# One written table orders a transformer layer; the key copies go ahead of the kind rows

## The chip, the cores and the metric

The kernel runs on the 8 cores of one Trainium2 chip. Each core takes one sequence of 256 positions with all the weights, and the cores exchange nothing. The metric is the device time in microseconds (us) of the slowest core: before the change it is 278.93 us, the median of three runs (278.4, 278.93 and 290.34).

The engines are TensorE (PE, and PEld for its weight loads), VectorE (DVE), ScalarE (ACT), GpSimd (POOL) and SyncE (SP), which here issues every DMA. The engines run apart and meet only at semaphores.

## The reference

One decoder layer in three blocks, each on a layer norm of the running sum x (8 x 256 x 256, float32):

```python
x = x + attn(layernorm(x))       # 16 query heads of 128, 4 key heads, window of 64
x = x + xattn(layernorm(x), ctx) # 16 heads of 16; 1344 text keys and 257 image keys,
                                 # each kind with its own weights, norm and softmax; outputs added
x = x + ffn(layernorm(x))        # router, 8 experts of width 256, the best 2 of each row
```

In the second block q and k pass through an RMS norm, and the sum of the text and image attention goes through an output projection. In the third the gates of the two best experts are scaled to sum to one, and each expert is `silu(x @ Wg) * (x @ Wu) @ Wd`.

## The kernel before, in words

The whole program is one list of steps, `SCHEDULE`. Each engine walks through the same list and emits its own part of each step. So one list sets the order on all five engines, and a step's place matters to an engine only against the other steps in which that engine has a part. Bank numbers of the accumulation memory (8 banks) are dealt out by `bank_uses` in the order of the list.

Steps that the prediction speaks of, in the order of the work:

- `kv.t`, `sq.t`, `ct.j`: keys and values of context tile t (13 tiles, in 7 chunks j), the squares of the keys, transposes of the context. `ak`, `aq`, `vt`: keys, queries, values of the first attention. `kr.0` and `kr.1` (POOL) turn the sums of squares of tiles 0 to 5 and 6 to 12 into inverse roots; `sc.j` (DVE) scales the keys with them, `kt.j` transposes them, and `ks.j` and `kp.j` split each key into three bfloat16 parts in the tile `kp`. The last `kp.6` on POOL completes the semaphore `k_split`.
- First attention in eight pieces i: `s.i` scores, `e.i` exponentials, `n.i` norm, `t.i` transpose, `v.i` times values. `o.t.p` is the output projection of row tile t, in four parts; row tile 1 needs the pieces 4 to 7.
- `kd.g` (SP): seven DMAs each that copy the split keys of head group g from `kp` into the big tile `KS` (28 in all; the profile shows `KS` as ks_made and ks_wq, since it lies on earlier tiles).
- `krow` (SP): two DMAs that write the **kind rows**, two rows at the foot of each half of `KS` that say whether a key is text or image. Their source `kind` is a view of the tile `qparts`.
- `x1`, `xa`, `xT`, `q`, `qsq`, `qr`, `qx` of row tile 0 or 1: second layer norm, query projection, its RMS norm, its split into bfloat16 parts in `qparts`, and its move into `QS`. Since `qr.0` overwrites the bytes of `kind`, DVE waits at `qr.0` for the kind rows to have landed (`kind_rows`, line 1098).
- Four phases of the second attention (two halves of the heads by two row tiles). `mx.ph.h.c` computes the scores of head h of phase ph for one of four chunks of keys and takes their maximum (DVE from the accumulation memory, or an ACT copy and one `hm` on DVE). `mred.ph` and `mpost.ph` bring the maxima into a row of `QS` by a DMA on SP. Then 13 steps `st` (scores, exponentials on ACT) and `pv` (times values) per phase. The `mx` of the next phase run between the `st` and `pv` of this one. `st.0` waits for `mpost.0` and for the kind rows.
- `oev`, `otr`, `atr`, `oproj`, `ln3`, `cT`, `router`, `gates`: end of the block, third layer norm, router. `wd.e` loads expert e, `ws.e` splits its weights (POOL, for the last two ACT as well), `g`, `ht`, `d`, `sum` are the experts' products.

Before the change the list is put together by functions: a table `FRONT`, a class `Context` that feeds in the key work, dictionaries with offsets for what goes behind which step.

Of the kernel before, what the change touches and what calls it, by code (L numbers as in the profile page):

```python
# [133 lines left out]

class Context:

    def __init__(self):
        self.made, self.squared = 0, 0
        self.after = [(6, g) for g in ([("kr", 0)], [], [("sc", 0)], [("kt", 0), ("sc", 1), ("ks", 0)],
                                       [("kp", 0), ("kt", 1), ("sc", 2), ("ks", 1)], [("kp", 1), ("kt", 2), ("ks", 2)])]
        self.after += [(13, g) for g in ([("kr", 1), ("kp", 2)], [], [("sc", 3)], [("kt", 3), ("sc", 4)],
                                         [("ks", 3), ("kt", 4), ("sc", 5)], [("ks", 4), ("kt", 5), ("kp", 3), ("sc", 6)],
                                         [("ks", 5), ("kt", 6), ("kp", 4)], [("ks", 6), ("kp", 5)],
                                         [("kp", 6), ("krow",)] + [("kd", g) for g in range(NG)])]

    def product(self):

        t = self.made
        self.made += 1
        j, i = chunk_of(t)
        last = t + 1 == CHUNKS[j][1]
        return [("kv", t)] + self.squares(t) + ([("ct", j + 2)] if last and j + 2 < NCH else [])

    def squares(self, until):
        out = [("sq", t) for t in range(self.squared, until)]  # L160
        self.squared = until
        return out

    def next(self):

        if not self.after or self.after[0][0] > self.made:
            return []
        need, group = self.after.pop(0)
        return (self.squares(need) if self.squared < need else []) + group


def schedule():

    context = Context()
    ev = [("ln",), ("ct", 0)] + context.product() + [("xt",), ("ct", 1)]
    for e, keys in FRONT:
        for _ in range(keys):
            ev += context.product()
        ev += [e] + context.next()


    early = maxima(0)

    def some(n):
        return [early.pop(0) for _ in range(min(n, len(early)))]

    behind = {3: [("o", 0, 0), ("o", 0, 1)], 4: [("o", 0, 2), ("o", 0, 3), ("x1", 0)], 5: [("xa", 0), ("xT", 0)], 6: [("q", 0), ("qsq", 0)],
              7: [("qr", 0)]}
    for i in range(-2, NSTEP):
        ev += [("n", i)] if i >= 0 else []  # L190
        ev += [("s", i + 2)] if i + 2 < NSTEP else []
        ev += [("v", i - 1)] if i == 4 else []
        ev += [("e", i + 1)] if 0 <= i + 1 < NSTEP else []
        ev += [("t", i)] if i >= 0 else []
        ev += [("v", i - 1)] if i >= 1 and i != 4 else []
        ev += context.next() + behind.get(i, [])
    while context.after:
        ev += context.next()
    ev += [("o", 1, 0), ("o", 1, 1), ("v", NSTEP - 1), ("qx", 0, 0), ("qx", 0, 1)]
    ev += [("o", 1, 2), ("qx", 0, 2), ("qx", 0, 3)] + some(8) + [("o", 1, 3)] + some(4) + [("x1", 1)]  # L200
    ev += some(5) + [("xa", 1)] + some(2) + [("xT", 1)] + some(2) + [("q", 1), ("qsq", 1)]
    ev += some(len(early)) + [("mred", 0), ("mpost", 0), ("qr", 1), ("wd", 0), ("wd", 1), ("wrd",), ("xb", 0), ("xb", 1)]


    mid = {s: [] for s in range(XSTEP)}
    end = {s: [] for s in range(XSTEP + 1)}
    for ph in range(1, NPH):
        s0, s1 = max(0, KT_TILES * (ph - 1) - 3), KT_TILES * ph - 3
        units = maxima(ph)
        for i, e in enumerate(units):  # L210
            at, part = divmod(i * (s1 - s0) * 3 // len(units), 3)
            (mid if part == 0 else end)[s0 + at].append(e)
        end[s1 - 1] += [("mred", ph)]
        end[s1] += [("mpost", ph)]
    for at, steps in ((2, [("qx", 1, 0), ("qx", 1, 1)]), (4, [("qx", 1, 2), ("qx", 1, 3)])):
        end[at] += steps
    for ph in range(NPH - 1):
        mid[KT_TILES * (ph + 1) + 2] += [("otr", ph)]
    for at, steps in ((29, [("wr",)]), (30, [("atr", 0)]), (32, [("oproj", 0)]), (33, [("ln3", 0)]), (35, [("cT", 0)]),
                      (37, [("router", 0)]), (38, [("gates", 0)])):  # L220
        end[at] += steps
    for e, at in ((0, 9), (1, 17), (2, 25), (3, 33), (4, 40), (5, 45)):
        end[at] += [("ws", e), ("wd", e + W_RAW)]
    mid[XSTEP - 1] += [("g", 0)]
    for s in range(XSTEP):
        ev += [("st", s)] + mid[s]
        if s:
            ev += [("pv", s - 1)]
        if s and s % KT_TILES == 0:
            ev += [("oev", s // KT_TILES - 1)]  # L230
        ev += end[s]
    ev += [("g", 1), ("pv", XSTEP - 1), ("oev", NPH - 1), ("ws", 6), ("otr", NPH - 1), ("ht", 0)]

    chain = {2: [("atr", 1), ("ws", 7)], 3: [("oproj", 1)], 4: [("ln3", 1)], 5: [("cT", 1)], 6: [("router", 1)], 7: [("gates", 1)]}
    for u in range(2, NU + 2):
        ev += [("g", u)] if u < NU else []
        ev += chain.get(u, [])
        ev += [("ht", u - 1)] if u <= NU else []
        ev += [("d",) + UNITS[u - 2][::-1]]
        ev += [("sum", UNITS[u - 2][1])] if UNITS[u - 2][0] == E - 1 else []  # L240
    return ev
# [1074 lines left out]
```

## Time and profile before

| what | value |
|---|---|
| median of three runs | 278.93 us |
| the profiled execution's own time | 279.25 us |
| span of its slowest core (core 2) | 277.4 us |
| spans of the eight cores | 274.9 to 277.4 us |
| mean granted TensorE clock of the cores | 0.968 to 0.98 |
| TensorE busy | 232.5 us, 84% of the span |
| VectorE busy | 156.3 us, 56% |
| ScalarE busy | 136.4 us, 49% |
| GpSimd busy | 65.5 us, 24% |

Read it by stages. Up to about 66 us TensorE is busy nearly all the time with the projections. From there to 115 us the first attention hands over between the engines. To 139 us the maxima of the first phase run with VectorE ahead. From 139 to 232 us the four phases run with TensorE as the fullest engine, and from 232 us on the experts. A mean over the span hides these differences, so the rows below are for single stretches.

### The profile page before, as it was taken

To read this page: it belongs to the slowest core of one execution; us is meant where nothing else is said; L and a number is where in the kernel's file an instruction comes from. 1 tells how busy PE (TensorE), PEld (TensorE's weight loads), DVE (VectorE), ACT (ScalarE), POOL (GpSimd) and SP (SyncE) were. 2 spreads that over 40 slices of the span, in tenths; PEclk is the share of its full clock that TensorE was granted. 3 is DMA by queue.
4 is the path that set the end of the run, shared out by engine and by line. 5 is a ranking of instruction groups with operands and counts; after the bars stand their busy time and mean duration, and the time that the engine had idled before them with its cause. 6 is when DMAs were issued, how large, how long until landed. Compare 5 with 4: busy or idle time off the path is not lost.

```text
span 277.4 us, 5570 instructions; the slowest of 8 cores (274.9 to 277.4 us)
## 1 busy us (share of the span) xinstructions
PE 232.5 (84%) x2185; PEld 164.8 (59%) x2188; DVE 156.3 (56%) x381; ACT 136.4 (49%) x284; POOL 65.5 (24%) x89
## 2 busy tenths in 40 slices
PE   1688999998798966877198999999979997977995
PEld 1256656567687745532055566666646775866884
DVE  0513238543873355298765977987886604465332
ACT  3021422374983243545248558658557886434221
POOL 6000330035131022024039800000704902800000
PEclk9999999999999999999669999999999999999999
DMA  4889992000001799999373021021030340000000
GB/s 121 174 251 220 285 313 68 1 1 2 0 0 26 120 130 129 127 130 142 50 232 113 5 65 54 2 74 45 4 113 4 94 138 0 2 0 0 21 0 19
DMA packets 18791, 22.71 MB, mean 82 GB/s; under 512 B 2411, under 2 KB 15404, under 8 KB 18766
## 3 DMA queue, kind: packets, MB, share of 16 engines
q1 hardware_dynamic: 18766, 22.37, 37.2%
q8 instruction: 17, 0.28, 0.5%
q14 instruction: 8, 0.07, 0.1%
HBM read 16.24 MB, written 0.26 MB: 59 GB/s over the span
## 4 chain that ended last, share of the span: by engine, by line
PE 59%; DVE 20%; DMA 6%; issue 6%; ACT 5%; SPq 2%; POOL 1%; DVEq 0%; ACTq 0%
PE psum L563 9%; PE psum L749 9%; PE psum L731 7%; PE psum L713 7%; PE psum L670 6%; PE psum L568 6%; DMA ctxk<-in_ctx 6%; PE psum L650 5%; DVE copied L1120 4%; DVE xmax L1116 3%; PE psum L640 2%; DVE PA L1033 2%; DVE ks_wq L1078 2%; PE psum L630 1%; DVE OT L1039 1%
## 5 line engine op out<-in xcount | busy, mean ns | idle before, releaser
L926 ACT ACTIVATE PX<-psum 128x1024 f32<-128x1024 f32 (+1 forms) x52 | 53.2, 1024 | 23.6 <-PE psum L731 23.1
L1116 DVE TENSOR_REDUCE xmax<-psum 128x1 f32<-128x448 f32 (+1 forms) x104 | 53.5, 557 | 16.2 <-PE psum L713 15.6
L749 PE MATMUL psum<-PX,Vc 128*17 128x128 f32 (+1 forms) x896 | 35.0, 278 | 0.4 <-ACT Osb L932 0.3
L1271 POOL TENSOR_TENSOR w3p<-w,w3p 128x512 fp32r<-128x512 f32 x24 | 30.0, 1279 | 12.3 <-ACT w3p L944 11.8
L670 PE MATMUL psum<-ks_made 128*128 128x512 f32 (+2 forms) x56 | 26.6, 634 | 4.6 <-DMA ks_made<-in_wT_v 2.9
L749 PEld LDWEIGHTS psum<-PX,Vc 128*17 128x17 f32 (+1 forms) x896 | 20.1, 97 | 10.2 <-issue 7.1
L563 PE MATMUL psum<-w3p,XT 128*128 128x512 f32 x96 | 25.1, 397 | 0.0
L1189 DVE SCALAR_TENSOR_TENSOR hf<-silu,gate,psum 128x256 f32<-128x256 f32 x16 | 7.7, 479 | 27.2 <-ACT silu L955 27.2
L713 PE MATMUL psum<-ks_wq,QS 112*128 112x448 bf16 x64 | 20.1, 361 | 2.9 <-DVE xmax L1116 2.9
L713 PE MATMUL psum<-ks_made,QS 112*128 112x448 bf16 x64 | 18.3, 338 | 3.0 <-DVE xmax L1116 1.7
L563 PEld LDWEIGHTS psum<-w3p,XT 128*128 128x128 f32 x96 | 16.9, 188 | 3.0 <-issue 0.2
L568 PE MATMUL psum<-XT,ks_wq 128*128 128x256 f32 x80 | 18.7, 380 | 0.0
L731 PE MATMUL psum<-QS,ks_made 114*128 114x128 bf16 (+1 forms) x208 | 16.8, 226 | 2.3 <-DMA QS<-mT 2.3
L568 PEld LDWEIGHTS psum<-XT,ks_wq 128*128 128x128 f32 x80 | 15.0, 190 | 5.4 <-issue 3.5
L731 PEld LDWEIGHTS psum<-QS,ks_made 114*128 114x128 bf16 (+1 forms) x208 | 14.4, 103 | 4.9 <-issue 3.0
L670 PEld LDWEIGHTS psum<-ks_made 128*128 128x128 f32 (+2 forms) x56 | 9.4, 188 | 13.0 <-issue 10.2
L650 PE MATMUL psum<-wo,OT 128*128 128x256 f32 x64 | 14.9, 384 | 2.6 <-DVE OT L1039 2.6
L1054 DVE TENSOR_TENSOR ctxk<-psum,ks_made 128x256 f32<-128x256 f32 (+2 forms) x14 | 5.9, 421 | 19.9 <-PE psum L670 14.5
L955 ACT ACTIVATE silu<-psum 128x256 f32<-128x256 f32 x16 | 6.2, 385 | 21.5 <-PE psum L563 21.5
L563 PE MATMUL psum<-w3p,hT 128*128 128x256 f32 x96 | 15.3, 294 | 1.6 <-DVE hT L1194 1.6
L731 PE MATMUL psum<-QS,ks_wq 114*128 114x128 bf16 (+1 forms) x208 | 16.0, 220 | 0.0
L731 PEld LDWEIGHTS psum<-QS,ks_wq 114*128 114x128 bf16 (+1 forms) x208 | 12.8, 99 | 4.1 <-issue 2.7
(156 smaller groups left out, 369.9 us busy)
## 6 DMA issues: line engine op xcount, KB each, us to landing
ks_made<-kp SPq DMA_DIRECT2D x14, 200.1 KB, 9.4
ks_wq<-kp SPq DMA_DIRECT2D x14, 200.1 KB, 19.5
ks_wq<-in_L_attn_Wq SPq DMA_DIRECT2D x4, 512.0 KB, 11.2
...
```

Of the source, the lines that this page charges most:

```text
L563: mm = pe.matmul(dst, stationary(s_), moving(m_), start=first and k == 0, stop=last and k == 2)
L568: mm = pe.matmul(dst, w[:, f, head * HD:(head + 1) * HD], XT[:, f, :], start=(f == 0), stop=(f == FT - 1))
L650: mm = pe.matmul(dst[:, 0:D], OT[:, h, t * P:(t + 1) * P], wo[:, h, :], start=(h == 0), stop=(h == HQ - 1))
L670: mm = pe.matmul(dst[r0:r1, :], ctxT[:, j % 2, f, i0 * P + r0:i0 * P + r1], xkv_w[i][:, f, :], start=(f == 0), stop=(f == FT - 1))
L713: pe.matmul(dst[:, 0:kn], QS[0:KROWS, g, h % 4, qt * P:(qt + 1) * P], KS[half][0:KROWS, h // 4, h % 4, k0:k0 + kn], start=True, stop=True) ...
L731: mm = pe.matmul(psum[0:kn, b + h // 4, (h % 4) * P:(h % 4 + 1) * P], KS[half][0:XROWS, h // 4, h % 4, t * P:t * P + kn], QS[0:XROWS, 2 * ...
L749: mm = pe.matmul(OBv[32 * r:32 * r + VW, v // (MIX + 1), gg * P:(gg + 1) * P], Vc[0:kn, v, HH * half + h, :], PX[0:kn, s % XP_RING, gg, r ...
L926: act.activation(PX[0:kn, s % XP_RING, :, :], psum[0:kn, b:b + 2, :], ACT.Exp, scale=float(XD) ** -0.5).then_inc(done, 1)
L1116: dve.tensor_reduce(xmax[:, ph, h, c:c + 1], src[:, 0:MAX_CHUNKS[c][1]], X_AXIS, ALU.max).then_inc(done, 1)
L1120: dve.tensor_scalar(text, text, NO_SCORE, NO_SCORE, ALU.max, ALU.max, accum_out=xmax[:, arg[0], arg[1], 0:1]).then_inc(copied_max, 1)
L1189: dve.scalar_tensor_tensor(out=hf[:, u % 2, :], in0=silu[:, u % 2, :], scalar=gate[:, t, ex:ex + 1], in1=src[:, F:2 * F], op0=ALU.mult, op ...
L1271: ins = pool.tensor_tensor(w3p[ex][:, 1, j, :, :], w3[:, ex % W_RAW, j, :, :], w3p[ex][:, 0, j, :, :].bitcast(F32), ALU.subtract)
```

## The change

The functions that put the list together are gone. In their place stands `ORDER`, a text with all 491 steps, which `schedule` reads. The steps are the same 491; their order is new almost everywhere. Four rows of the table, with the places of `kd`, `krow` and `qr.0`:

```diff
-FRONT = [(("ak", 0), 0), (("ak", 1), 1), ...
-class Context:
...
+ORDER = """
...
+vt.0 sq.5 vt.1 sc.0 sq.6 kv.8 ct.5 ks.0 aq.2 sc.1 kt.0 kp.0 sq.7 kv.9 kv.10 ct.6 sq.8 aq.3 kt.1 ks.1 sc.2 kv.11 sq.9 kp.1 sq.10
+sq.11 aq.4 kr.1 sq.12 kv.12 kt.2 ks.2 kind kp.2 s.0 aq.5 aq.6 sc.3 sc.4 aq.7 e.0 sc.5 kt.3 s.1 kt.4 kd.0 n.0 ks.3 s.2 e.1 kp.3 t.0
+n.1 e.2 s.3 kt.5 ks.4 sc.6 n.2 ks.5 v.0 t.1 e.3 s.4 t.2 n.3 kp.4 v.1 v.2 ks.6 e.4 s.5 kp.5 kt.6 t.3 kd.1 o.0.0 kd.2 kp.6 s.6 v.3
+o.0.1 n.4 o.0.2 n.5 o.0.3 e.5 x1.0 kd.3 t.4 s.7 v.4 e.6 t.5 xa.0 xT.0 e.7 qsq.0 n.6 t.6 q.0 v.5 n.7 v.6 t.7 o.1.0 krow qr.0 v.7
+qx.0.0 qx.0.1 o.1.1 mx.0.0.0 o.1.2 mx.0.0.1 mx.0.0.2 mx.0.0.3 mx.0.1.0 hm.0.0 mx.0.1.1 mx.0.1.2 mx.0.1.3 mx.0.2.0 o.1.3 mx.0.2.1
...
+"""
 def schedule():
...
+    def event(word):
+        name, *arg = word.split(".")
+        return (name,) + tuple(int(a) for a in arg)
+    return [event(word) for word in ORDER.split()]
```

In SP's part three waits change. The waits that stood at `krow` alone become a function, called at `krow` and at each `kd`; and the router's loads wait for the output projection of row tile 1, for which the first `wd` waited ahead of them until now.

```diff
+            def wait_front_done():
+
+                wait_all_read(sp, [("kv", t) for t in range(KT_TILES)])
+                wait_all_read(sp, [("ak", k) for k in range(2)])
+                sp.wait_ge(k_split, NCH)
+
                 if kind_ == "krow":

                     sp.wait_ge(kind_cast, 1)
-                    wait_all_read(sp, [("kv", t) for t in range(KT_TILES)])
-                    wait_all_read(sp, [("ak", k) for k in range(2)])
-                    sp.wait_ge(k_split, NCH)
+                    wait_front_done()
...
                     g = arg[0]
                     half, r = divmod(g, 2)
+                    wait_front_done()
...
                 elif kind_ == "wrd":
+                    wait_read(sp, "o", NT - 1)
```

SP, from its last load of the front to the first load of an expert. L527 (L456 in the change) are the kind rows, L534 (L464) the copies of the keys. Before:

```order
L516 DMA xo_b<-in_L_xattn_o_b 128x256
L527 DMA ks_made<-qparts 2x8x1601
L527 DMA ks_wq<-qparts 2x8x1601
L534 DMA ks_made<-kp 16x4x1601 x14
L534 DMA ks_wq<-kp 16x4x1601 x14
L538 DMA QS<-mT 2x8x128
```

And in the change:

```order
L441 DMA xo_b<-in_L_xattn_o_b 128x256
L464 DMA ks_made<-kp 16x4x1601 x14
L464 DMA ks_wq<-kp 16x4x1601 x14
L456 DMA ks_made<-qparts 2x8x1601
L456 DMA ks_wq<-qparts 2x8x1601
L472 DMA wr<-in_L_ffn_Wr 128x2x8
```

The two kind rows move from ahead of the 28 key copies to behind them.

DVE, from the last but one copy of the first attention's output (`v.6`) to the first maxima. The five instructions from L1103 (L1034) on are `qr.0`. Before:

```order
L1039 COPY OT<-psum 128x8x64
L1103 SCALAR_TENSOR_TENSOR qraw<-qraw,q_rstd,norm_q 128x256
L1105 CAST qparts<-qraw 128x16x16
L1107 TENSOR_TENSOR xn<-qraw,qparts 128x256
L1108 CAST qparts<-xn 128x16x16
L1110 TENSOR_TENSOR qparts<-xn,qparts 128x16x16
L1039 COPY OT<-psum 128x8x64
L1116 TENSOR_REDUCE xmax<-psum 128x1 x3
```

And in the change:

```order
L970 COPY OT<-psum 128x8x64
L1034 SCALAR_TENSOR_TENSOR qraw<-qraw,q_rstd,norm_q 128x256
L1036 CAST qparts<-qraw 128x16x16
L1038 TENSOR_TENSOR xn<-qraw,qparts 128x256
L1039 CAST qparts<-xn 128x16x16
L1041 TENSOR_TENSOR qparts<-xn,qparts 128x16x16
L970 COPY OT<-psum 128x8x64
L1047 TENSOR_REDUCE xmax<-psum 128x1 x2
```

Here nothing moved: `qr.0` keeps its place on DVE, with its wait for the kind rows, ahead of the last copy `v.7` and of all maxima.

## Rows read from the trace of the kernel before

**Rows 1.** The page's head, and busy time, share and instructions of each engine.

```profile
span 277.4 us, 5570 instructions; the slowest of 8 cores (274.9 to 277.4 us)
PE 232.5 (84%) x2185; PEld 164.8 (59%) x2188; DVE 156.3 (56%) x381; ACT 136.4 (49%) x284; POOL 65.5 (24%) x89
```

**Rows 2.** Stages: window, length, busy us by engine, PEclk, DMA share, GB/s.

```profile
139.00:232.00 93.00, 88.03 (x1460) 58.42 (x1458) 64.91 (x144) 63.74 (x75) 31.20 (x25) 0.97 0.23 70
232.00:277.40 45.40, 38.17 (x230) 32.35 (x230) 20.50 (x62) 16.89 (x38) 7.61 (x6) 0.99 0.02 6
```

**Rows 3.** Timeline of SP's queue: start us, us, what (xcount).

```profile
86.19 0.79 SPq L527 DMA_DIRECT2D ks_made<-qparts  x1
87.03 0.67 SPq L527 DMA_DIRECT2D ks_wq<-qparts  x1
87.73 14.95 SPq L534 DMA_DIRECT2D ks_made<-kp  x14
102.72 9.67 SPq L534 DMA_DIRECT2D ks_wq<-kp  x14
136.35 0.67 SPq L538 DMA_DIRECT2D QS<-mT  x1
```

**Rows 4.** DMA landings, issues at 87.7 and at 111.7: size, us from issue to landing.

```profile
ks_made<-kp SPq DMA_DIRECT2D x1, 200.1 KB, 6.5
ks_wq<-kp SPq DMA_DIRECT2D x2, 200.1 KB, 23.7
```

**Rows 5.** Small loads issued behind a large one; timeline, then landings (issues from 24.0 on).

```profile
25.22 2.20 SPq L508 DMA_DIRECT2D norm_k<-in_L_xattn_norm_k_w  x2
ks_wq<-in_L_attn_Wq SPq DMA_DIRECT2D x1, 512.0 KB, 11.1
norm_k<-in_L_xattn_norm_k_w SPq DMA_DIRECT2D x2, 0.5 KB, 7.1
```

**Rows 6.** Windows of 2 us, columns as in Rows 2.

```profile
88.00:90.00 2.00, 1.95 (x12) 1.70 (x12) 0.00 (x0) 0.00 (x0) 0.00 (x0) 1.00 0.24 62
94.00:96.00 2.00, 2.00 (x11) 1.67 (x10) 0.00 (x0) 0.00 (x0) 0.00 (x0) 1.00 1.07 128
134.00:136.00 2.00, 0.37 (x1) 0.09 (x1) 1.18 (x5) 0.00 (x0) 0.00 (x0) 0.50 0.14 23
142.00:144.00 2.00, 2.00 (x25) 1.05 (x26) 1.13 (x2) 0.67 (x1) 0.89 (x1) 0.58 1.01 322
```

**Rows 7.** Timeline from `qr.0` to `st.0`; in brackets idle before, and releaser.

```profile
107.56 0.48 DVE L1103 SCALAR_TENSOR_TENSOR qraw<-qraw,q_rstd,norm_q 128x256 f32<-128x256 f32 x1
109.19 0.88 ACT L907 ACTIVATE qparts<-qparts 128x256 bf16<-128x256 bf16 x2 [0.16 <-DVE qparts L1108]
112.19 0.61 PE L701 MATMUL psum<-identb,qparts 128*112 128x128 bf16 x8
113.22 1.97 PE L650 MATMUL psum<-wo,OT 128*128 128x256 f32 x8 [0.43 <-DVE OT L1039]
115.47 0.84 PE L713 MATMUL psum<-ks_made,QS 112*128 112x448 bf16 x4
116.35 0.43 DVE L1116 TENSOR_REDUCE xmax<-psum 128x1 f32<-128x257 f32 x1 [3.27 <-PE psum L713]
138.26 1.01 PE L731 MATMUL psum<-QS,ks_made 114*128 114x128 bf16 x8 [2.25 <-DMA QS<-mT]
```

**Rows 8.** Timeline at the second norm batch and at the last key part.

```profile
66.53 1.46 DVE L1064 TENSOR_SCALAR ctxk<-ctxk,k_rstd 128x256 f32<-128x256 f32 x2 [4.51 <-POOL k_rstd L1216]
77.54 0.74 ACT L882 ACTIVATE kp<-psum,norm_k 128x193 bf16<-128x193 f32 x2 [0.31 <-PE psum L681]
85.20 0.89 POOL L1250 TENSOR_TENSOR kp<-ks_wq,kp 128x386 bf16<-128x386 f32 x1 [3.28 <-ACT kp L889]
```

**Rows 9.** Waits of PE, 139 to 232 us and 232 us to the end.

```profile
PE psum L713 <- DVE xmax L1116: 2.9, 3, 1.8
PE psum L778 <- DVE XN L998: 1.6, 1, 1.6
```

More of the change, by code:

```diff
@@ L129, in maxima @@
     return out + behind
-FRONT = [(("ak", 0), 0), (("ak", 1), 1), (("aq", 0), 1), (("aq", 1), 1), (("ak", 2), 1), (("ak", 3), 2), (("vt", 0), 1), (("vt", 1), 0),
-         (("aq", 2), 1), (("aq", 3), 2), (("aq", 4), 1), (("kind",), 0), (("aq", 5), 1), (("aq", 6), 0), (("aq", 7), 0)]
-class Context:
[L142 to L169, printed above, removed]
@@ L172, in schedule @@
-def schedule():
[L174 to L241, printed above, removed]
@@ new lines @@
+ORDER = """
+ct.0 ln kv.0 sq.0 ct.1 xt kv.1 ak.0 sq.1 ct.2 ak.1 kv.2 sq.2 kv.3 kv.4 ct.3 aq.0 kr.0 aq.1 kv.5 ak.2 ct.4 kv.6 sq.3 ak.3 kv.7 sq.4
+vt.0 sq.5 vt.1 sc.0 sq.6 kv.8 ct.5 ks.0 aq.2 sc.1 kt.0 kp.0 sq.7 kv.9 kv.10 ct.6 sq.8 aq.3 kt.1 ks.1 sc.2 kv.11 sq.9 kp.1 sq.10
+sq.11 aq.4 kr.1 sq.12 kv.12 kt.2 ks.2 kind kp.2 s.0 aq.5 aq.6 sc.3 sc.4 aq.7 e.0 sc.5 kt.3 s.1 kt.4 kd.0 n.0 ks.3 s.2 e.1 kp.3 t.0
+n.1 e.2 s.3 kt.5 ks.4 sc.6 n.2 ks.5 v.0 t.1 e.3 s.4 t.2 n.3 kp.4 v.1 v.2 ks.6 e.4 s.5 kp.5 kt.6 t.3 kd.1 o.0.0 kd.2 kp.6 s.6 v.3
@@ new lines @@
+o.0.1 n.4 o.0.2 n.5 o.0.3 e.5 x1.0 kd.3 t.4 s.7 v.4 e.6 t.5 xa.0 xT.0 e.7 qsq.0 n.6 t.6 q.0 v.5 n.7 v.6 t.7 o.1.0 krow qr.0 v.7
+qx.0.0 qx.0.1 o.1.1 mx.0.0.0 o.1.2 mx.0.0.1 mx.0.0.2 mx.0.0.3 mx.0.1.0 hm.0.0 mx.0.1.1 mx.0.1.2 mx.0.1.3 mx.0.2.0 o.1.3 mx.0.2.1
+mx.0.2.2 x1.1 mx.0.2.3 mx.0.3.0 mx.0.3.1 qx.0.2 mx.0.3.2 hm.0.2 mx.0.3.3 xa.1 wrd mx.0.4.0 qx.0.3 mx.0.4.1 xT.1 mx.0.4.2 q.1
+mx.0.4.3 hm.0.3 mx.0.5.0 mx.0.5.1 mx.0.5.2 mx.0.5.3 mx.0.6.0 mx.0.6.1 mx.0.6.2 hm.0.5 mx.0.6.3 mx.0.7.0 qsq.1 mx.0.7.1 wd.0 mx.0.7.2
@@ new lines @@
+hm.0.6 mx.0.7.3 mred.0 mpost.0 wd.1 st.0 qr.1 mx.1.0.0 st.1 mx.1.0.1 xb.0 mx.1.0.2 mx.1.0.3 qx.1.0 pv.0 mx.1.1.0 xb.1 mx.1.1.1 pv.1
+mx.1.1.2 st.2 mx.1.1.3 mx.1.2.0 qx.1.1 mx.1.2.1 st.3 mx.1.2.2 pv.2 mx.1.2.3 mx.1.3.0 mx.1.3.1 mx.1.3.2 pv.3 mx.1.3.3 qx.1.2 mx.1.4.0
+st.4 qx.1.3 hm.1.3 mx.1.4.1 st.5 mx.1.4.2 pv.4 mx.1.4.3 mx.1.5.0 st.6 mx.1.5.1 st.7 pv.5 mx.1.5.2 mx.1.5.3 mx.1.6.0 pv.6 mx.1.6.1
+st.8 mx.1.6.2 mx.1.6.3 mx.1.7.0 pv.7 ws.0 ws.1 mx.1.7.1 mx.1.7.2 st.9 mx.1.7.3 mred.1 mx.2.0.0 pv.8 st.10 mx.2.0.1 mpost.1 pv.9
@@ new lines @@
+st.11 mx.2.0.2 mx.2.0.3 pv.10 mx.2.1.0 st.12 mx.2.1.1 mx.2.1.2 pv.11 st.13 mx.2.1.3 oev.0 pv.12 wd.2 mx.2.2.0 st.14 mx.2.2.1
+mx.2.2.2 mx.2.2.3 pv.13 mx.2.3.0 st.15 mx.2.3.1 otr.0 pv.14 mx.2.3.2 st.16 st.17 mx.2.3.3 mx.2.4.0 mx.2.4.1 pv.15 pv.16 mx.2.4.2
+mx.2.4.3 mx.2.5.0 st.18 st.19 mx.2.5.1 mx.2.5.2 wd.3 hm.2.3 pv.17 mx.2.5.3 mx.2.6.0 st.20 mx.2.6.1 pv.18 st.21 mx.2.6.2 mx.2.6.3
+pv.19 mx.2.7.0 mx.2.7.1 st.22 pv.20 mx.2.7.2 mx.2.7.3 wd.4 st.23 mred.2 pv.21 mx.3.0.0 pv.22 mx.3.0.1 mx.3.0.2 mpost.2 st.24 pv.23
@@ new lines @@
+mx.3.0.3 mx.3.1.0 mx.3.1.1 st.25 mx.3.1.2 pv.24 mx.3.1.3 mx.3.2.0 st.26 mx.3.2.1 pv.25 mx.3.2.2 oev.1 mx.3.2.3 ws.2 st.27 mx.3.3.0
+st.28 mx.3.3.1 otr.1 pv.26 pv.27 mx.3.3.2 st.29 mx.3.3.3 mx.3.4.0 pv.28 st.30 mx.3.4.1 pv.29 atr.0 hm.3.3 mx.3.4.2 mx.3.4.3 wr st.31
+pv.30 mx.3.5.0 mx.3.5.1 ws.3 mx.3.5.2 st.32 pv.31 mx.3.5.3 oproj.0 mx.3.6.0 mx.3.6.1 mx.3.6.2 st.33 pv.32 pv.33 ln3.0 st.34 mx.3.6.3
+st.35 mx.3.7.0 mx.3.7.1 mx.3.7.2 pv.34 ws.4 mx.3.7.3 wd.5 mred.3 cT.0 st.36 pv.35 mpost.3 st.37 st.38 pv.36 router.0 st.39 pv.37
@@ new lines @@
+st.40 oev.2 pv.38 st.41 st.42 gates.0 pv.39 ws.5 pv.40 st.43 wd.6 pv.41 pv.42 st.44 st.45 pv.43 otr.2 st.46 pv.44 pv.45 st.47 st.48
+pv.46 st.49 pv.47 st.50 pv.48 pv.49 st.51 g.0 g.1 pv.50 oev.3 pv.51 ht.0 ws.6 otr.3 g.2 ws.7 atr.1 g.3 ht.1 wd.7 d.0.0 oproj.1 ht.2
+g.4 d.0.1 d.0.2 ln3.1 g.5 ht.3 g.6 cT.1 ht.4 ht.5 d.0.3 router.1 g.7 ht.6 d.0.4 gates.1 g.8 ht.7 d.0.5 g.9 d.0.6 ht.8 g.10 d.0.7
+g.11 ht.9 d.1.0 ht.10 g.12 d.1.1 d.1.2 ht.11 ht.12 g.13 d.1.3 g.14 ht.13 g.15 d.1.4 sum.0 ht.14 d.1.5 ht.15 sum.1 d.1.6 d.1.7
```

## The prediction, made before the changed kernel was run

> **What bounds the kernel now.** I read the page's head first [rows 1]: TensorE is the fullest engine with 84%, which says little yet, as it is a mean over stages. The windows by stage say more: from 139 us to 232 us TensorE is busy 88.0 of 93 us, and from 232 us on 38.2 of 45.4 us [rows 2]. So the second attention and the experts are bound by TensorE, and a new order can only win back idle time there, at most 5.0 and 7.2 us. Between 66 and 139 us it is another matter: work goes from engine to engine, and in the background the split keys are copied. That background is what I look at next, since the change moves two DMAs in it.
>
> SP's timeline has the sequence [rows 3]: at 86.19 us (the last key part is ready, [rows 8]) SP issues the two kind rows, from 87.73 us the 28 key copies; the last is issued just before 112.4 us. The landings tell how far the engines of the DMA lag behind the issues: the first copy lands 6.5 us after its issue, the last two, issued from 111.7 us on, 23.7 us after theirs [rows 4], so at about 135.5 us. A copy that needs 23.7 us to land is not slow, it stands in line: the DMA moves 128 GB/s from 94 us on at a share of 1.07, and it runs dry in the window from 134 us [rows 6]. 28 copies of 200.1 KB are 5.74 MB, at 128 GB/s 44.8 us; from 87.7 to 135.5 us are 47.8 us, so the line is full but for 3 us at its head, where the kind rows are in it and only 62 GB/s move [rows 6].
>
> Before the change this line hides: the maxima of the first phase begin at 116 us with group 0, and the other half's keys are asked for only behind `st.0` at 138.26 us [rows 7].
>
> **The change, part by part.**
>
> *The kind rows go behind the key copies on SP.* `qr.0` on DVE keeps its place and its wait for them. In the trace it starts at 107.56 us [rows 7], with the kind rows issued 21 us before. In the change they are issued behind 28 copies. Issuing those took 14.95 + 9.67 = 24.6 us [rows 3], and their line is not worked off before 135.5 us. All 30 transfers are the same bytes in either order, so the last of them lands when the last landed before, if the first is issued at the same time. So the kind rows land at about 135.5 us, less what `k_split` gains.
>
> Bounds for that landing: small transfers can pass a large one by a little. Two loads of 0.5 KB issued at 25.22 us land 7.1 us later, at 32.3 us, while a 512 KB load issued before them, from 24.0 us on, lands after 11.1 us, at 35.1 us [rows 5]. That is 3 us ahead, so -3 us is one end. The other end is +3 us: the slow head of 3 us may come again at the tail, where nothing overlaps it. I take the middle, 0.
>
> The Trainium skill (DMA: Bandwidth & Descriptors, "Why a DMA increments its semaphore by 16 and not by 1") says that a DMA from SP is spread over the largest number of DMA engines up to 16 that divides the slowest dimension of both its sides. By that the kind rows, with 2 rows, would run on 2 engines, 50 KB on each; at a sixteenth of the 128 GB/s in the trace that is an estimate of 6.2 us behind the copies, and the sum below would be 3 us higher.
>
> *`k_split` comes earlier.* The copies start when the last key part is done, 86.1 us [rows 8]. In the trace the second norm batch holds DVE 4.51 us for POOL's root and is scaled from 66.53 us [rows 8]. The table puts `kv.12` and `sq.12` ahead of `ks.2` and `kind`; the square then need not wait behind the cast of `kind` on ACT. That gives the root some 2 us earlier, and `sc.3` to `sc.5` run in what was DVE's idle time. Against that, `kt.6`, whose ACT part runs at 77.54 us [rows 8], now stands behind `s.5` on TensorE and `e.4` and `kp.5` on ACT, so the last part loses some of it. I take -2 us; ends -4.5 us (all of the 4.51 us) and +2 us. The kind rows then land at 133.5 us, and `qr.0` starts 25.9 us later than at 107.56 us. DVE has `v.7` and all maxima queued behind it, TensorE stands at `qx.0.0`, ACT at the copies of `qr.0`. All that the new order gains in the first attention, beyond `k_split`, ends in this wait.
>
> *From `qr.0` to `st.0`.* Before: 107.56 to 138.26 us, 30.7 us [rows 7]. Two things differ. TensorE has `o.1.1` and `o.1.2` between `qx.0.1` and `mx.0.0.1`, where `o.1.0` and `o.1.1` were done in DVE's shadow before; and it has stood idle for over 20 us. In the trace the granted clock is 0.50 of full, 1.2 GHz, where TensorE was busy 0.37 of 2 us, and it is back at 2.4 GHz within the window from 142 us, 4 to 6 us after `st.0` [rows 6, 7]. Step by step: `qparts` ready 2.5 us after `qr.0` starts (109.19 + 0.88 less 107.56); two `qx`, 0.61 us in the trace, 1.2 us at half clock; `o.1.1`, 1.97 us in the trace, 3.7 at half clock; `o.1.2` 1.9 us at full clock; the first `mx` 0.8 us (0.84 us for four). The first maximum on DVE comes after 10.1 us, against 8.8 us (116.35 less 107.56). DVE's work behind that is the same. So +1.3 us, rounded 1.5; ends -1.5 us (DVE's small gaps in this stretch filled) and +6 us (half clock through the phase). `st.0` starts 25.9 + 1.5 = 27.4 us later than before.
>
> *The second attention and the experts.* The steps are the same, many `st` stand one or two places earlier. In the trace TensorE waits for DVE's maxima 2.9 us there and 1.6 us for the third layer norm [rows 9]; the rest of the idle 5.0 us and 7.2 us [rows 2] is short. The one long piece at half clock, up to 142 us, comes again. I take -4 us, a third of the 12.2 us; ends -9 us (three quarters) and +3 us (a hand-over that used to fit now misses, of the size of the 2.9 us).
>
> *Edits costed at nothing.* The four waits of `kd` are one wait met four times, with nothing behind them on SP but the kind rows. The router's loads go ahead of the first expert's with the wait that this had, and are wanted only for the router. `wd.0` now stands ahead of `mpost.0` on SP; both its waits are met well before the maxima are done. `wd.2` falls behind `mpost.1` and so comes later in the phase, but its expert is multiplied only behind the last `pv`, and POOL is busy 24% of the span [rows 1]. Were that cover gone, an expert's `g` would wait for its `ws`, which nothing in these rows makes likely.
>
> **The sum.** 279.25 + 27.4 - 4 = 302.65, say 302.5 us. The profiled execution lies 0.3 us above the median of 278.93 us, which I leave inside the rounding.
>
> **Rivals.**
>
> *A, the kind rows land soon after their issue* (slower, but little, or no change). If the DMA served a late small transfer out of turn, they would land some 2 to 6 us after an issue at 84.2 + 24.6 = 108.8 us, so at about 113 us. `qr.0` comes 5.5 us late, TensorE stays warm: 279.25 + 5.5 - 4 = 281 us. For it speaks the overtaking by 3 us [rows 5]; against it the steady growth from 6.5 to 23.7 us [rows 4]: it would take some 20 us of overtaking. The Trainium skill (DMA: Bandwidth & Descriptors, "Queues, rings and completion order") says that completion on a queue does not follow the order of issue, since each DMA engine works its own ring; but it also says that a ring is worked off in order, and on every ring stand key copies. I give this 0.07.
>
> *B, no wait at all, and faster.* The mechanism is SP's issue rate. The second 14 copies were issued at 0.69 us each, the first at 1.07 us, with the kind rows ahead of them [rows 3]. At 0.69 us all 28 take 19.3 us, the kind rows go out at 103.5 us, and if they also land in 2 us as the QS row does (136.35 to 138.26 us, [rows 3, 7]), that is 105.5 us, ahead of the 107.56 us at which `qr.0` wants them. Then only gains are left: 2 us of `k_split`'s and the same for the attention behind it, 4 us in the later stages, and up to 2 us at the first copies: 279.25 - 8 = 271 us. It decides at the landing: before 107 us it is this case, later the wait begins. It needs the overtaking of A in full as well, so 0.05.
>
> *C, worse than forecast.* The landing of the kind rows at its late end, half clock through the first phase, and an order behind it that gains nothing: 27.4 + 3 + 4.5 = 35 us, so 314 us and above. 0.08.
>
> *D, the change does not do what it says.* The table's order reaches every engine by the same loop; SP's listing shows the moved DMAs. Nothing is left of this rival.
>
> **The numbers.** The forecast has 0.80. Its own range, from the bounds above (landing 3 us either way, `k_split` -2.5 and +4, the restart -3 and +4.5, later stages -5 and +7 about the values taken, not all at once), is 293 to 312 us. I give 292 to 312 us, which leaves out A, B and C. Against 278.93 us a difference of 2%, 5.6 us, is about what a measurement tells from none: faster is below 273.4 us (B, 0.05), slower above 284.5 us (the forecast and C, 0.88), between them A, 0.07.
>
> **What will show it.** Right: DVE idle some 25 us ahead of L1034, put down to the DMA into ks_made or ks_wq from `qparts`, from about 107 to 133 us; TensorE's clock at 0.5 in that window; SP's last issue of L456 near 110 us with a landing 20 us and more behind. Landing wrong: L1034 starts near 113 us. `k_split` wrong: the first L464 starts later than 86 us. Restart wrong: more than 35 us or less than 29 us from L1034 to the first L662. Later stages wrong: the stretch from the first L662 to the end, 139.1 us now, longer than 142 or shorter than 130 us.

## The result and the profile after

The changed kernel takes 302.71 us (median of 4 runs, 299.89 to 313.46), the kernel before on the same chip 284.63 us (median of 4, 278.4 to 290.87). The ratio is 1.083, with a 95% interval of 1.068 to 1.098: slower. The ratios here leave out runs in which one half of the chip was disturbed, the medians do not; where too few runs are left, no ratio is given and the profiled run is read, which in the first and the third experiment is itself such a disturbed one.

The page of the changed kernel, its head, the engines' busy time, and three rows of the span in 40 slices (7.5 us each, in tenths):

```profile
span 300.3 us, 5580 instructions; the slowest of 8 cores (295.8 to 300.3 us)
PE 231.9 (77%) x2188; PEld 166.9 (56%) x2188; DVE 158.7 (53%) x381; ACT 135.4 (45%) x284; POOL 65.5 (22%) x89
...
PE   1769999998998500003963599999998999999996
...
PEclk9979999999999955555897589999999999999999
...
DMA  6799890000059999960030300163000333000001
```

The work is the same: TensorE is busy 231.9 us, before 232.5 us [rows 1]. But in four slices, from 105 to 135 us, TensorE has a 0, and its clock is down to 5 tenths from 105 to 142 us. The DMA is at 9 from 90 to 127 us and then runs empty. TensorE waits there while the DMA works. SP's timeline (start us, us, what, count) shows what for:

```profile
84.49 13.29 SPq L464 DMA_DIRECT2D ks_made<-kp  x14
97.95 9.63 SPq L464 DMA_DIRECT2D ks_wq<-kp  x14
108.25 0.73 SPq L456 DMA_DIRECT2D ks_made<-qparts  x1
109.04 0.66 SPq L456 DMA_DIRECT2D ks_wq<-qparts  x1
152.27 0.38 SPq L483 DMA_DIRECT2D w<-in_L_ffn_Wg  x1
166.78 0.64 SPq L468 DMA_DIRECT2D QS<-mT  x1
```

Beside [rows 3], the copies are issued 3.2 us earlier and the kind rows 22 us later. The landing of the copies issued from 107.0 us on (size, us from issue to landing):

```profile
ks_wq<-kp SPq DMA_DIRECT2D x1, 200.1 KB, 27.0
```

So the last copies landed at about 134 us, against 135.5 us before [rows 4]. All these rows are of the slowest core, core 7 here and core 2 before. The kind rows landed when DVE could go on. Its timeline, with the first maximum and TensorE's first `st` (in brackets the idle time before, and what ended it):

```profile
99.47 0.69 DVE L970 COPY OT<-psum 128x512 f32<-128x512 f32 x1 [0.41 <-PE psum L571]
...
137.58 0.48 DVE L1034 SCALAR_TENSOR_TENSOR qraw<-qraw,q_rstd,norm_q 128x256 f32<-128x256 f32 x1 [37.42 <-DMA ks_wq<-qparts]
...
147.01 0.96 DVE L1047 TENSOR_REDUCE xmax<-psum 128x1 f32<-128x257 f32 x2 [6.77 <-PE psum L644]
...
168.68 1.01 PE L662 MATMUL psum<-QS,ks_made 114*128 114x128 bf16 x8 [2.25 <-DMA QS<-mT]
```

`v.6`, the last thing DVE does ahead of `qr.0`, is done at 100.2 us, and then DVE waits 37.4 us, until 137.58 us; before, `qr.0` started at 107.56 us without a wait [rows 7]. From there to `st.0` it is 31.1 us (30.7 before), and `st.0` stands at 168.68 us instead of 138.26 us, 30.4 us later. Windows (start:end, length, busy us of PE, PEld, DVE, ACT and POOL, PEclk, DMA share, GB/s) tell how the line of copies runs out, when the clock is back, and what the stages behind `st.0` cost:

```profile
100.00:102.00 2.00, 1.69 (x8) 1.54 (x9) 0.16 (x1) 0.50 (x1) 0.00 (x0) 1.00 1.06 122
...
132.00:134.00 2.00, 0.00 (x0) 0.00 (x0) 0.00 (x0) 0.00 (x0) 0.00 (x0) 0.50 0.24 34
134.00:136.00 2.00, 0.00 (x0) 0.00 (x0) 0.00 (x0) 0.00 (x0) 0.00 (x0) 0.50 0.12 24
...
144.00:146.00 2.00, 2.00 (x10) 1.64 (x10) 0.00 (x0) 0.54 (x1) 0.00 (x0) 0.96 0.00 0
...
168.70:262.00 93.30, 90.01 (x1480) 61.75 (x1480) 68.28 (x152) 65.56 (x82) 27.64 (x23) 0.97 0.20 61
262.00:300.30 38.30, 35.44 (x218) 30.80 (x216) 18.27 (x56) 14.94 (x35) 7.06 (x6) 1.00 0.02 8
```

Behind `st.0` the new order is the better one. From `st.0` to the end it takes 300.3 - 168.7 = 131.6 us; before, 277.4 - 138.3 = 139.1 us. TensorE's idle time in the two stages is 3.3 + 2.9 = 6.2 us, against 5.0 + 7.2 = 12.2 us in [rows 2]. Of the waits of [rows 9], the one for the third layer norm is gone, and DVE's maxima cost less (total us, times, longest us, from 168.6 us on):

```profile
PE psum L644 <- DVE xmax L1047: 1.5, 5, 0.7
```

So the result is a loss of 30.4 us ahead of `st.0`, and a gain of 7.5 us behind it.

### The profile page after: what moved, and what is told of

Its sections match the earlier page's. It is cut to its first block, busy times and chain, and to the rows that moved or that the text cites. A ratio compares the mean times of both kernels' runs of the same rounds, so it can differ in the third digit from the quotient of the medians.

```text
span 300.3 us, 5580 instructions; the slowest of 8 cores (295.8 to 300.3 us)
## 1 busy us (share of the span) xinstructions
PE 231.9 (77%) x2188; PEld 166.9 (56%) x2188; DVE 158.7 (53%) x381; ACT 135.4 (45%) x284; POOL 65.5 (22%) x89
## 4 chain that ended last, share of the span: by engine, by line
PE 55%; DVE 16%; DMA 13%; SPq 9%; ACT 3%; issue 3%; POOL 0%; DVEq 0%
PE psum L494 12%; DMA ks_wq<-qparts 9%; PE psum L680 9%; SPq L464 7%; PE psum L601 6%; PE psum L499 6%; PE psum L662 6%; DVE xmax L1047 5%; PE psum L644 5%; DMA ks_made<-in_L_xattn_v_b 4%; DVE copied L1051 3%; PE psum L554 2%; PE psum L581 2%; PE psum L738 1%; ACT PA L782 1%
## 5 line engine op out<-in xcount | busy, mean ns | idle before, releaser
L857 ACT ACTIVATE PX<-psum 128x1024 f32<-128x1024 f32 (+1 forms) x52 | 52.2, 1024 | 31.7 <-PE psum L662 31.4
L1047 DVE TENSOR_REDUCE xmax<-psum 128x1 f32<-128x448 f32 (+1 forms) x104 | 52.5, 555 | 15.2 <-PE psum L644 14.9
L680 PE MATMUL psum<-PX,Vc 128*17 128x128 f32 (+1 forms) x896 | 33.8, 278 | 0.6 <-ACT PX L857 0.6
L1202 POOL TENSOR_TENSOR w3p<-w,w3p 128x512 fp32r<-128x512 f32 x24 | 30.2, 1289 | 12.7 <-ACT w3p L875 12.2
L601 PE MATMUL psum<-ks_made 128*128 128x512 f32 (+2 forms) x56 | 27.8, 663 | 6.4 <-DVE Vc L986 3.2
L632 PE MATMUL psum<-identb,qparts 128*112 128x128 bf16 x32 | 3.7, 257 | 37.2 <-ACT qparts L838 37.1
L680 PEld LDWEIGHTS psum<-PX,Vc 128*17 128x17 f32 (+1 forms) x896 | 20.8, 98 | 9.4 <-issue 5.7
L632 PEld LDWEIGHTS psum<-identb,qparts 128*112 128x112 bf16 x32 | 3.1, 159 | 38.5 <-issue 37.5
L1034 DVE SCALAR_TENSOR_TENSOR qraw<-qraw,q_rstd,norm_q 128x256 f32<-128x256 f32 x2 | 1.1, 561 | 37.4 <-DMA ks_wq<-qparts 37.4
L838 ACT ACTIVATE qparts<-qparts 128x256 bf16<-128x256 bf16 (+1 forms) x6 | 2.7, 482 | 38.1 <-DVE qparts L1036 37.9
L581 PE MATMUL psum<-wo,OT 128*128 128x256 f32 x64 | 16.4, 409 | 0.4 <-DVE OT L970 0.4
```

The source lines that it names most:

```text
L581: mm = pe.matmul(dst[:, 0:D], OT[:, h, t * P:(t + 1) * P], wo[:, h, :], start=(h == 0), stop=(h == HQ - 1))
L601: mm = pe.matmul(dst[r0:r1, :], ctxT[:, j % 2, f, i0 * P + r0:i0 * P + r1], xkv_w[i][:, f, :], start=(f == 0), stop=(f == FT - 1))
L680: mm = pe.matmul(OBv[32 * r:32 * r + VW, v // (MIX + 1), gg * P:(gg + 1) * P], Vc[0:kn, v, HH * half + h, :], PX[0:kn, s % XP_RING, gg, r ...
L857: act.activation(PX[0:kn, s % XP_RING, :, :], psum[0:kn, b:b + 2, :], ACT.Exp, scale=float(XD) ** -0.5).then_inc(done, 1)
L1047: dve.tensor_reduce(xmax[:, ph, h, c:c + 1], src[:, 0:MAX_CHUNKS[c][1]], X_AXIS, ALU.max).then_inc(done, 1)
L1202: ins = pool.tensor_tensor(w3p[ex][:, 1, j, :, :], w3[:, ex % W_RAW, j, :, :], w3p[ex][:, 0, j, :, :].bitcast(F32), ALU.subtract)
```

## The experiments

Nine kernels, all with the whole computation. Two intervals carry the readings: from the row of maxima ready (`mT` cast on DVE) to `st.0`, which is 2.2 us before and after, and from `st.0` to the end.

### The kind rows put first again, in the new order

```diff
-... s.1 kt.4 kd.0 n.0 ... o.1.0 krow qr.0 ...
+... s.1 kt.4 krow kd.0 n.0 ... o.1.0 qr.0 ...
```

> The new order with one step moved: krow stands right ahead of kd.0, so SP issues the two kind rows before the 28 key copies, as before the change. Theory L (the kind rows wait in the line of the copies, and all else in the new order is a gain): they land near 92 us, DVE does not wait at qr.0, which starts right behind v.6, near 100 us instead of 137.6 us; st.0 comes some 30 us later, near 130 us, and the stretch from st.0 to the end stays at 131.6 us, so 262 us of span and about 264 us in all, 0.87 of the changed kernel and 0.94 to 0.95 of the kernel before. Rival N (the new order itself costs, the kind rows are a part of it): 279 us or more. Rival K (with qr.0 that early the line of key copies becomes the bound, since phase 1 needs the last group, which lands near 136 us): 267 to 271 us, with TensorE waiting for copies at the first mx.1.4.

Measured: 277.0 us, median of 6 (274.36 to 288.53), beside 281.97 us for the kernel before; the profiled run has 274.36 us. Timeline of DVE, SP and TensorE:

```profile
101.34 0.48 DVE L1032 SCALAR_TENSOR_TENSOR qraw<-qraw,q_rstd,norm_q 128x256 f32<-128x256 f32 x1
...
129.21 0.28 DVE L1063 CAST mT<-psum 16x128 bf16<-16x128 f32 x1 [0.55 <-PE psum L646]
...
137.28 0.38 SPq L481 DMA_DIRECT2D w<-in_L_ffn_Wg  x1
138.73 0.70 SPq L466 DMA_DIRECT2D QS<-mT  x1
...
142.16 1.01 PE L660 MATMUL psum<-QS,ks_made 114*128 114x128 bf16 x8 [12.99 <-DMA QS<-mT]
```

The whole loss is gone with this one edit: `qr.0` follows `v.6` at 101.34 us with no wait. But 264 us were expected, and the profiled run takes 10 us more. `mT` is ready at 129.21 us, 6.8 us earlier than before (136.04 us), and its row is issued only at 138.73 us. SP stood at `wd.0`, which the new order has ahead of `mpost.0` and which waits for all key copies. A new wait has taken the place of the one removed: on the eight cores `st.0` comes 10.9 to 13.4 us after `mT`. The prediction had costed this edit at nothing.

### The kind rows put last, in the old order

```diff
-krow kd.0 kd.1 kd.2 kd.3
+kd.0 kd.1 kd.2 kd.3 krow
```

> The order of the kernel before, with one step moved: krow stands right behind kd.3 instead of ahead of kd.0. Theory L: from the first key copy's issue to the landing of the kind rows are 53.1 us, as in the changed kernel, so with copies from 86.2 us on they land near 139 us, qr.0 starts there instead of at 107.6 us, st.0 near 170.5 us instead of 138.3 us, and the time is 279 + 32 = 311 us, 1.11 to 1.12 of the kernel before. Rival N (the wait comes about only with the rest of the new order): within 2% of 279 us.

Measured: 312.86 us (311.2 to 313.23), ratio 1.110, interval 1.103 to 1.118. DVE and TensorE, then the window from `st.0` on:

```profile
140.83 0.48 DVE L1032 SCALAR_TENSOR_TENSOR qraw<-qraw,q_rstd,norm_q 128x256 f32<-128x256 f32 x1 [32.39 <-DMA ks_wq<-qparts]
...
171.48 1.01 PE L660 MATMUL psum<-QS,ks_made 114*128 114x128 bf16 x8 [2.22 <-DMA QS<-mT]
```

```profile
171.50:311.20 139.70, 127.46 (x1695) 92.07 (x1695) 85.50 (x206) 81.04 (x115) 38.85 (x31) 0.98 0.17 49
```

The move of two DMAs makes the old kernel slower by 31 us, all by itself, and behind `st.0` it takes 139.7 us as ever. So the loss is that move's, and the gain behind `st.0` belongs to the rest of the order. The wait is 5 us shorter than the changed kernel's 37.4 us because the first attention ends later: DVE is free for `qr.0` at 108.4 us here and at 100.2 us there.

### The kind rows in the middle

```diff
-... t.3 kd.1 o.0.0 ... o.1.0 krow qr.0 ...
+... t.3 kd.1 krow o.0.0 ... o.1.0 qr.0 ...
```

> The new order with krow right behind kd.1, so 14 key copies ahead of the kind rows and 14 behind. Theory L: the 14th copy landed near 112 us in the changed kernel, the kind rows land 3 to 6 us behind it, at 115 to 118 us; DVE waits some 16 us at qr.0, and the time is the one of krow first plus 16, about 280 us. Rival F (a late small transfer lands when the line is empty, whatever stands ahead of it): qr.0 near 137 us and 302 us. Rival I (a small transfer lands a few us after its issue near 98 us): qr.0 near 103 us and 266 us.

Measured: 283.12 us in the profiled run (283.12 to 285.2 in 3).

```profile
96.59 0.74 SPq L454 DMA_DIRECT2D ks_made<-qparts  x1
...
116.57 0.48 DVE L1032 SCALAR_TENSOR_TENSOR qraw<-qraw,q_rstd,norm_q 128x256 f32<-128x256 f32 x1 [16.07 <-DMA ks_wq<-qparts]
```

With 0, 14 and 28 copies ahead of the kind rows, `qr.0` starts at 101.3 (no wait), 116.6 and 137.6 us. The landing follows the number of copies ahead, 20 us after an issue at 96.6 us, while the other 14 copies issued behind it did not delay it to 134 us. So the kind rows waited for what was issued ahead of them, and not for what was issued behind.

### The wait taken away, the place kept

The kind rows get a tile of their own; DVE need not wait for them at `qr.0`, and SP still issues them last.

```diff
-kind = <view of qparts>
+kind = sb("kind", [2, NKEY], BF16)[:, :]
...
-if u == 0: dve.wait_ge(kind_rows, 32)
```

> The new order as it is, krow behind all copies, but the kind rows' source has a tile of its own, so qr.0 overwrites nothing that they read and DVE has no wait there; st.0 still waits for them. Theory L: qr.0 starts near 100 us, the first phase's maxima end near 127 us, TensorE waits at st.0 until the kind rows land, near 137 us, and the time is 137.6 + 131.6 + 2 = 271 us. Rival S (something else than the wait of qr.0 holds the middle of the kernel): above 290 us. Rival H (the wait of st.0 is hidden): 264 us.

Measured: 276.98 us in the profiled run (two runs, the other 277.1).

```profile
103.22 0.48 DVE L1030 SCALAR_TENSOR_TENSOR qraw<-qraw,q_rstd,norm_q 128x256 f32<-128x256 f32 x1
...
138.75 0.64 SPq L466 DMA_DIRECT2D QS<-mT  x1
...
143.96 1.01 PE L660 MATMUL psum<-QS,ks_made 114*128 114x128 bf16 x8 [14.60 <-DMA QS<-mT]
```

Of the 302.1 us, 25 are given back with the kind rows still last. What the kernel paid for was, in the main, the wait for the shared buffer. The 271 us expected were missed by 6 us, since the wait of the first experiment is there too: `mT` is ready at 129.40 us, `st.0` starts 14.6 us later. The late landing is not quite free either. From SP's first load of `wd.0` to `st.0` it is 6.7 us here (5.8 to 6.8 us on the eight cores) and 4.9 us with the kind rows first (4.2 to 5.4 us).

### The first expert's load behind the row of maxima

```diff
 (with krow first)
-... mx.0.7.1 wd.0 mx.0.7.2 ... mred.0 mpost.0 wd.1 ...
+... mx.0.7.1 mx.0.7.2 ... mred.0 mpost.0 wd.0 wd.1 ...
```

> krow_first with one more step moved: wd.0 stands behind mpost.0, so SP no longer waits for all 28 key copies (37.3 us into its 137 us) before it may issue the first QS row. In e1 the row was ready at 129.4 us and issued at 138.7 us. Theory L (the row is issued at 129.4 us, but stands in the line of copies until they end near 137 us): st.0 starts at 137 to 138.5 us instead of 142.2 us, and the time is 4 us less than e1's, about 271 us. Rival P (only SP's place was the wait, a 4 KB row passes the line): st.0 near 131.5 us and 264 us. Rival Z: no change, 275 us.

Measured: 273.45 us, one run, beside 281.41 us before. SP and TensorE, and one window:

```profile
131.02 0.69 SPq L466 DMA_DIRECT2D QS<-mT  x1
139.94 0.38 SPq L481 DMA_DIRECT2D w<-in_L_ffn_Wg  x1
...
140.44 1.01 PE L660 MATMUL psum<-QS,ks_made 114*128 114x128 bf16 x8 [9.76 <-DMA QS<-mT]
```

```profile
136.00:138.00 2.00, 0.00 (x0) 0.00 (x0) 0.00 (x0) 0.00 (x0) 0.00 (x0) 0.50 0.96 104
```

SP issues the row 0.3 us after `mT`, and it lands 9.4 us later. The DMA is still full up to 138 us. From `mT` to `st.0` it is 9.7 us, against 12.95 us with `wd.0` ahead, so 3.2 us less. But the two runs differ in when the copies began, 90.50 us here and 87.45 us there, which is also why `st.0` missed the 137 to 138.5 us expected. Counted from the end of the line, which is where `wd.0` is let go, `st.0` came 4.9 us later in the first experiment and comes 0.5 us later here: by that the place of `wd.0` cost 4.4 us. The other 7.5 us above the normal 2.2 us are the line itself, which the row of 4 KB joins at its end. The line holds the 28 copies and behind them the router's two loads, 40 KB, which the new order issues at 116.3 us. No run has the two apart.

### The same row issued by ScalarE

```diff
+elif kind_ == "mpost" and arg[0] == 0:      # ScalarE's part
+    wait_read(act, *e)
+    act.dma_start(QS[...], mT[:, :]).then_inc(m_rows, 16)
```

> As e5, but ScalarE issues the DMA of the first QS row, so that it goes on ScalarE's queue and not behind the copies on SP's. Theory Q (the line is that of SP's queue; a row on another queue is served between its packets): the row lands 2 to 4 us after 129.4 us, st.0 starts near 132 us, and with 131 us from there to the end the time is about 265 us, 0.94 of the kernel before. Rival R (both queues share one line on the DMA engines): as e5, about 271 us. Rival K (phase 1 then waits for the last group's copies at 137 us): 267 to 270 us, with TensorE waiting at mx.1.4 or before.

Measured: 269.91 us (269.15 to 271.18), ratio 0.960, interval 0.955 to 0.965.

```profile
127.46 1.24 ACTq L852 DMA_DIRECT2D QS<-mT  x1
137.11 0.38 SPq L481 DMA_DIRECT2D w<-in_L_ffn_Wg  x1
...
137.68 1.01 PE L660 MATMUL psum<-QS,ks_made 114*128 114x128 bf16 x8 [10.57 <-DMA QS<-mT]
```

The row gains nothing by its own queue: 10.2 us from issue to `st.0`, 9.4 us from SP. Theory Q has fallen, rival R fits. Again `st.0` comes 0.6 us after `wd.0` is let go, and on all eight cores of this run and of the one above it is 0.5 to 0.6 us. This run's `mT` was ready 3.6 us earlier (127.15 against 130.71 us), and `st.0` came 2.8 us earlier. The DMA queues by window show when the row moved (queue, packets, MB, share of 16 engines; SP's is q1, ScalarE's q10). First 132 to 134 us, then 134 to 136 us, then 136 to 137 us:

```profile
q1 hardware_dynamic: 92, 0.24, 102.4%
...
DMA packets 420, 0.13 MB, mean 63 GB/s; under 512 B 395, under 2 KB 395, under 8 KB 418
q1 hardware_dynamic: 418, 0.11, 63.1%
...
q1 hardware_dynamic: 41, 0.01, 6.7%
q10 hardware_dynamic: 18, 0.00, 1.9%
```

None of the row's 18 packets moved before 136 us, 8.5 us after its issue. The Trainium skill (DMA: Bandwidth & Descriptors, "Queues, rings and completion order") says that each DMA engine takes turns between the queues that have work, a packet at a time; by that rule these packets would have moved soon after 127.5 us, and this trace doesn't show it. The same section says that the write that counts a DMA as landed waits for all earlier writes of its DMA engine, across queues; that would explain a late landing, but not late packets. What held them isn't settled here. The 395 packets under 512 B at the end of the line fit the router's loads, which so had a part in what the row waited for; how many us they added isn't shown.

### Half old, half new

The list is cut at `st.0`. One kernel has the new order up to there, kind rows first and `wd.0` still ahead of `mpost.0` (its expectation says behind; so it is compared with the first experiment), and the old order from there on. The other has the old order up to `st.0` and the new one behind it. In both, the three steps `qr.1`, `xb.0` and `xb.1` stand ahead of `st.0`, as in the old order.

> The steps up to st.0 in the new order, with krow ahead of kd.0 and wd.0 behind mpost.0, and all steps from st.0 on in the order before the change. Theory B (the order behind st.0 is a gain of its own of 7.5 us: 139.1 us from st.0 to the end before, 131.6 us in the change): st.0 where e5 has it, the stretch behind it 139 us, the time some 8 us above e5's. Rival A (that stretch is shorter because of what was done ahead of it): within 2 us of e5.

> The steps up to st.0 in the order before the change, with krow ahead of the copies as it was, and all steps from st.0 on in the new order. Theory B: st.0 at 138 us as before, 131.6 us from there to the end, so 7.5 us less than the kernel before, a ratio of 0.973. Rival A: a ratio of 1.00 with 139 us behind st.0.

Measured: new front, old rest 285.75 us (one run, with 281.41 us before); old front, new rest 272.59 us (271.86 to 274.85), ratio 0.972, interval 0.965 to 0.979. `st.0` of the first, then of the second with its window behind it:

```profile
144.58 1.01 PE L660 MATMUL psum<-QS,ks_made 114*128 114x128 bf16 x8 [13.15 <-DMA QS<-mT]
```

```profile
138.79 1.01 PE L660 MATMUL psum<-QS,ks_made 114*128 114x128 bf16 x8 [2.25 <-DMA QS<-mT]
...
138.80:270.10 131.30, 125.16 (x1695) 92.48 (x1695) 84.43 (x206) 79.98 (x115) 38.86 (x31) 0.98 0.17 52
```

From `st.0` to the end the three kernels with the old order behind it (before, and the second and this first half) take 139.1, 139.7 and 139.3 us. The six with the new one and kd.3 in its place (the changed kernel, the experiments 1, 3, 4, 5 and 6) take 130.4 to 131.7 us, and so does the second half here, 131.3 us. The gain of 8 us doesn't depend on what came before.

### The last seven copies behind the row of maxima

```diff
 (with krow first and wd.0 behind)
-... o.0.3 e.5 x1.0 kd.3 t.4 ... mpost.0 wd.0 ...
+... o.0.3 e.5 x1.0 t.4 ... mpost.0 kd.3 wd.0 ...
```

> As e5 (krow ahead of kd.0, wd.0 behind mpost.0, the first QS row on SP's queue again), but kd.3, the last seven of the 28 copies, stands behind mpost.0. Theory L (what a small DMA waits for is the bytes issued ahead of it): the line of 21 copies ends near 124 us, the QS row, ready at 127 to 131 us, lands 2 us after its issue, and st.0 starts at 130 to 133 us instead of 137.7 us (e6) and 140.4 us (e5). The last group's copies then land near 144 us, and mx.1.4.0, 10 us behind st.0, waits up to 3 us for them. Time 264 to 268 us, 0.94 to 0.95 of the kernel before. Rival W (the late group's copies cost in phase 1 what the row gains): 270 us, 0.96. Rival V (the QS row's wait has another cause than the line): st.0 near 138 us.

Measured: 268.34 us (267.44 to 271.26), before 281.12 us, ratio 0.954, interval 0.945 to 0.964. It beats both kernels.

```profile
129.67 0.68 SPq L465 DMA_DIRECT2D QS<-mT  x1
130.54 5.34 SPq L461 DMA_DIRECT2D ks_wq<-kp  x7
131.59 1.01 PE L659 MATMUL psum<-QS,ks_made 114*128 114x128 bf16 x8 [2.27 <-DMA QS<-mT]
144.88 0.39 SPq L480 DMA_DIRECT2D w<-in_L_ffn_Wg  x1
144.89 0.35 PE L641 MATMUL psum<-ks_wq,QS 112*128 112x448 bf16 x1 [2.82 <-issue]
...
144.90:150.00 5.10, 5.10 (x54) 3.66 (x55) 4.11 (x7) 2.75 (x4) 0.00 (x0) 0.67 0.69 178
131.60:266.90 135.30, 125.94 (x1695) 93.24 (x1695) 85.04 (x206) 80.58 (x116) 38.82 (x31) 0.97 0.25 61
```

With the line empty the row lands in 1.9 us, and `st.0` starts 2.2 us after `mT`; with the copies ahead of it that was 9.7 us, so 7.5 us are won there. The copies' move isn't free. They are now late for the maxima of the last group, where TensorE waits 2.8 us: it goes on at 144.89 us, when SP's `wd.0`, which waits for the same copies, is let go at 144.88 us. Its clock, 1.00 from 136 to 144.9 us, is 0.67 over the next 5.1 us. From `st.0` on it takes 135.3 us, 4.1 us longer than the 131.2 us of the fifth experiment, so 3.4 us of the 7.5 stay. Beside the row on ScalarE's queue (0.960, interval 0.955 to 0.965) that is no difference clear of noise, and rival W's 0.96 lies inside this interval too.

## Why the prediction was right, and where it was not

Forecast 302.5 us, measured 302.71 us. The mechanism was the one forecast, but three of its terms were off, by +4.1, -1.1 and -3.5 us against the profiled run, and cancelled. That the number is this close is luck.

- **The mechanism**: shown. DVE stood at `qr.0` for the kind rows behind 28 copies, at clock 0.50. The move alone costs 31 us in the old order, and putting it back alone removes it in the new one. Rival A fell: the kind rows landed 28.5 us after their issue at 109.04 us. So did rival B, a gain without a wait.
- **The start of the line** (`k_split` -2): -1.7 us, 84.49 against 86.19 us, and -1.6 us between the medians of the eight cores (81.8 and 83.4 us). The root of the second batch is there 1.9 us earlier, as forecast (DVE scales from 64.63 us). But in the experiments with this front the line starts anywhere from 79.8 to 89.6 us, over all their cores, so a difference of 2 us can't be told from scatter.
- **The landing** (133.5 us): `qr.0` came at 137.58 us, +4.1. The step that failed is "all 30 transfers are the same bytes in either order, so the last of them lands when the last landed before". The copies took from 84.5 to 134 us, 49.5 us, where they took 47.8 us before: +1.8. That is scatter between cores and not the change: the eight cores have about 46 to 51 us before and 48 to 50 us in the change, and the medians are 0.1 us apart. Then came the kind rows alone, 3.5 us here and 3.5 to 4.0 us on the eight cores; ahead of the copies they had put off the first copy by 1.5 us (86.19 to 87.73 us): +2.0. The late start adds the last 0.3. So about 2 us of the miss are the mechanism's, and they are the slow head that the prediction put at up to +3 us at the tail and then took at 0. The DMA share of 0.12 from 134 us on is 2 of 16 DMA engines; ahead of the copies this lay beside the copies' start, behind them nothing fills the other 14. The order of a line does change its length, by what its narrow transfers leave idle at the end. The rule of the Trainium skill that the prediction used here (DMA: Bandwidth & Descriptors, "Why a DMA increments its semaphore by 16 and not by 1"), 2 DMA engines for 2 rows, agrees with this 0.12. The estimate of 6.2 us that the prediction made from it was too long: each of the two moved about 24 / 2 = 12 GB/s, not a sixteenth of 128.
- **The wait** was to be "some 25 us" and was 37.4 us. The new order ends the first attention 7.5 us earlier here (`v.6` at 99.47 against 106.96 us), which the prediction had not sized; as it said, the wait swallowed all of it. It is worth having only when the kind rows are early.
- **The restart**: 31.1 us from `qr.0` to `st.0`, 32.2 forecast, -1.1. The first maximum came after 9.4 us (10.1 forecast), and the clock was at 0.96 in the window from 144 us.
- **The late stages**: -7.5 us, -4 forecast, so -3.5. The term was undersized: half of TensorE's 12.2 us of idle time went (6.0 us), not a third, and the halves show that this gain stands by itself (0.972).
- **Edits costed at nothing**: `wd.0` ahead of `mpost.0` was free only because the kind rows were late. The reason given, that both its waits are met well before the maxima are done, was taken from a trace in which the maxima ended at 136 us, after the last copy. With the maxima at 129 us the copies are not done, SP stands at `wd.0`, and `st.0` comes 13 us after `mT`. In the changed kernel `wd.0` was issued at 152.27 us, 14 us ahead of the row, so nothing of it showed. The waits of `kd` cost nothing that a run shows. The router's loads cost nothing in the changed kernel, where they are issued at 151.19 us with the line empty. In the experiments in which `qr.0` does not wait they join the line ahead of the row of maxima (issued at 113.26 us in the first experiment, landed some 23.5 us later), and no run tells what that costs.

Put together: where `qr.0` does not wait, the new order's front is worth 7 to 8 us up to `mT` (by the median of the eight cores 125.9 to 126.9 us in the six kernels with it, 133.7 us before). The line of copies takes it away again ahead of `st.0` where all of it stands ahead of the row (2.2 us become 10 to 15), and the order behind `st.0` gives 8 us.
